# Layer 0 cross attention on eight cores: the query projection at the front of a turn, the value transposes between two halves of attending, the query copies ahead of the exponentials

## The diff under test

The order of work within a turn changes on PE and ACT; no operation is added, removed or resized. On PE the projection of the queries of tile t+2 moves from between the two parts of the scores to the front of the turn, ahead of the first part and of the output product, and the order of the banks follows (`USES`). The transposes of the values of tile t move from ahead of the second phase of attending to between its two halves. On ACT the four copies of the queries move ahead of the first exponential of the turn.

```diff
-    USES = (("y", -2), ("q", 2), ("k", 2), ("v", 0), ("va", 0), ("vb", 0))
+    USES = (("q", 2), ("y", -2), ("k", 2), ("v", 0), ("va", 0), ("vb", 0))
...
# PE
                 for t in cross.TURNS[2:]:
+                    if cross.real(t + 2):
+                        project_q(t + 2)
                     if cross.real(t + 1):
                         cross_scores(t + 1, 0)
                     if cross.real(t - 2):
                         cross_output(t - 2)
-                    if cross.real(t + 2):
-                        project_q(t + 2)
                     if cross.real(t + 1):
                         cross_scores(t + 1, 1)
                     if cross.real(t + 2):
...
                         cross_attend(t - 1, 0, 1)
                     if cross.real(t):
                         cross_turn_probs(t)
+                    if cross.real(t - 1):
+                        cross_attend(t - 1, 1, 0)
                     if cross.real(t):
                         turn_v(t)
                     if cross.real(t - 1):
-                        cross_attend(t - 1, 1, 0)
                         cross_attend(t - 1, 1, 1)
...
# ACT
                 for t in cross.TURNS[2:]:
-                    if cross.real(t + 1):
-                        cross_exps(t + 1, 0)
                     if cross.real(t + 2):
                         keep_q(t + 2)
                     if cross.real(t + 1):
+                        cross_exps(t + 1, 0)
                         cross_exps(t + 1, 1)
                     if cross.real(t + 2):
                         keep_k(t + 2)
```

## The program it belongs to

```python
def _L0_xattn_ref(x, cond, Wq, bq, Wk, bk, Wv, bv, Wo, bo):
    B, C, T = x.shape                      # 32, 64, 512
    H, W = (HEADS, WINDOW)                 # 8, 16
    q = _pointwise(Wq, bq, x)
    k = _pointwise(Wk, bk, cond)
    v = _pointwise(Wv, bv, cond)
    k = jnp.pad(k, ...); v = jnp.pad(v, ...)
    k_win = k[:, :, idx].reshape(B, H, hd, T, W)
    v_win = v[:, :, idx].reshape(B, H, hd, T, W)
    dots = jnp.einsum('bhdt,bhdtw->bhtw', qh, k_win) * scale
    attn = jax.nn.softmax(dots, axis=-1)
    out = jnp.einsum('bhtw,bhdtw->bhdt', attn, v_win)
    return _pointwise(Wo, bo, out.reshape(B, C, T))

x = _layernorm(x + _L0_attn_ref(x, ...))
x = _layernorm(x + _L0_xattn_ref(x, ctx_4096, ...))
x = _layernorm(x + _L0_ffn_ref(x, ...))
...                                        # layer 1: attention, cross attention, feed-forward
```

## Baseline

| what | value |
|---|---|
| time before, median of 3 runs | 1321.65 us (1315.43 to 1402.76) |
| the profiled execution, its own time | 1320.61 us |
| span of its slowest core (the one shown) | 1318.7 us; all cores 1296.0 to 1318.7 us |
| PE busy | 1081.6 us, 82% |
| DVE busy | 991.6 us, 75% |
| ACT busy | 663.6 us, 50% |
| POOL busy | 394.3 us, 30% |
| granted PE clock, mean of the core | 0.866 |

### One profiled run, no edit

One profiled execution on the slowest core, in us unless ns is written; L12 is line 12 of the kernel. 1 busy time (PEld: TensorE's weight loads), 2 busy tenths in 40 slices (PEclk: granted clock), 3 DMA queues, 4 the chain that ended last, 5 costly groups with the idle time before them and its releaser, 6 DMA issues. The chain is left out here.

```text
span 1318.7 us, 34377 instructions; the slowest of 8 cores (1296.0 to 1318.7 us)
## 1 busy us (share of the span) xinstructions
PE 1081.6 (82%) x15002; PEld 680.6 (52%) x15002; DVE 991.6 (75%) x1462; ACT 663.6 (50%) x962; POOL 394.3 (30%) x285
## 2 busy tenths in 40 slices
PE   2798989888998889995699999987538999966477
PEld 1455655555666666663344444433415666624454
DVE  2778888866688878875777479989963589869754
ACT  2456556564556655653222279879922444423121
POOL 0455555541333234333000022214720011114411
PEclk9899999998989998977799999996758888867579
DMA  5111111121121211101210022252437367502100
GB/s 147 49 34 49 51 51 39 39 92 39 43 73 58 73 43 57 52 11 46 68 33 17 1 96 100 94 182 96 152 67 227 96 188 201 164 26 52 53 10 17
DMA packets 55378, 98.51 MB, mean 75 GB/s; under 512 B 14428, under 2 KB 17596, under 8 KB 53852
## 3 DMA queue, kind: packets, MB, share of 16 engines
q1 hardware_dynamic: 55228, 96.31, 23.6%
HBM read 75.58 MB, written 20.71 MB: 73 GB/s over the span
## 5 line engine op out<-in xcount | busy, mean ns | idle before, releaser
L1799 PE MATMUL f0g_ps_w<-f0x_xqT,f0u_wgu 128*128 128x512 f16 (+1 forms) x1056 | 232.6, 381 | 6.4 <-ACT f0g_up L1861 5.1
L1799 PEld LDWEIGHTS f0g_ps_w<-f0x_xqT,f0u_wgu 128*128 128x128 f16 (+1 forms) x1056 | 105.5, 101 | 128.9 <-ACT f0g_up L1861 7.5
L1420 POOL TENSOR_TENSOR a_pr<-a_pr,a_cross_rs 128x1024 f32<-128x1024 f32 x32 | 60.5, 1910 | 151.0 <-DVE a_cross_rs L1296 151.0
L2078 POOL TENSOR_SCALAR f_inner<-f0g_gate_count,f0g_gate_par 128x512 f32<-128x512 uint16 (+1 forms) x44 | 33.7, 767 | 214.4 <-ACT f0g_gate_count L1851 214.4
L1135 ACT ACTIVATE a_pr<-a_sc 128x1024 f32<-128x1024 f32 x32 | 33.8, 1058 | 106.6 <-DVE a_sc L1286 106.6
L921 PEld LDWEIGHTS a_ps_s<-a_kp,a_full 32*64 32x64 f32 x4096 | 71.5, 145 | 29.4 <-issue 29.4
L921 PE MATMUL a_ps_s<-a_kp,a_full 32*64 32x32 f32 x4096 | 76.5, 228 | 12.1 <-issue 12.1
L809 PE MATMUL a_ps_qkv<-a_w_all,f0w_wd 128*128 128x512 f16 (+1 forms) x384 | 69.3, 339 | 14.9 <-DVE f0w_wd L57 14.9
L1282 DVE TENSOR_REDUCE a_cross_mx<-a_ps_s 128x32 f32<-128x1024 f32 x32 | 39.1, 1222 | 44.5 <-PE a_ps_s L921 44.3
L1840 ACT ACTIVATE f_inner<-f0g_ps_w 128x512 f32<-128x512 f32 (+1 forms) x44 | 26.3, 597 | 90.4 <-PE f0g_ps_w L1799 90.4
L1964 DVE TENSOR_REDUCE f0g_gate_ends<-f_inner 128x1 f32<-128x512 f32 (+1 forms) x44 | 30.1, 684 | 45.5 <-ACT f_inner L1840 45.3
(11 more groups left out here) (337 smaller groups left out, 2726.8 us busy)
## 6 DMA issues: line engine op xcount, KB each, us to landing
up_scratch<-f0g_up SPq DMA_DIRECT2D x40, 256.0 KB, 2.4
f0x_xqT<-up_scratch SPq DMA_DIRECT2D x10, 1024.0 KB, 4.8
x_after<-a_xn SPq DMA_DIRECT2D x32, 256.0 KB, 2.3
h_stage<-in_latent_q SPq DMA_DIRECT2D x8, 1024.0 KB, 8.9
h_stage<-in_latent_o SPq DMA_DIRECT2D x8, 1024.0 KB, 9.6
a_xt<-in_x SPq DMA_DIRECT2D x16, 256.0 KB, 2.7
a_xt<-x_after SPq DMA_DIRECT2D x16, 256.0 KB, 2.7
f0u_xg<-x_after SPq DMA_DIRECT2D x16, 256.0 KB, 2.6
```

The costliest lines, as they stand in the source:

```text
L1420: nc.gpsimd.tensor_tensor(part, part, cross.per_row(cross.rs, g).unsqueeze(2).broadcast_to([P, 2 * cross.SLOTS, cross.SPAN]), ALU.mult).th ...
L1799: mm = pe.matmul(ps_w[0:r, bank, :], wgu[:, a, m, c, it * P:it * P + r], xqT[:, g, b, c, :], start=(c, a, b) == products[0], stop=(c, a, b ...
```

## Timing with the edit

Run time went up by 0.83%.

The kernel after takes 1337.13 us (median of 42 runs) against 1326.53 us for the kernel before on the same chips (42 runs). The ratio is 1.0083, with a 95% interval from 1.0058 to 1.0109: 0.8% slower, about 11 us. The profiled execution took 1338.64 us; the spans of its cores are 1309.7 to 1336.7 us.

The account below looks back on a forecast made before the run. The change was taken to act only in layer 0's cross attention, 295 of 1319 us, with PE busy nearly throughout and closely coupled to DVE. 12 + 4 - 7 gave about 9 us slower, 1328 us, 8 times in 10 between 1305 and 1346.

Parts of the forecast that it names:

- The total: Whole kernel: about 9 us slower, 1328 us from a base near 1319 us; chance of staying within 2%: 0.84.
- The transposes would no longer cover the wait for the picking: Second phase of attending, layer 0 cross attention: 1.04 us more in each of 11 turns, about 0.3 us in four others.
- The queries in front would gain 7 us and cost 4 us: PE's turn: removed waits gain 6 to 8 us; VectorE's later start on scores costs 0.3 us net in 15 turns.
- The 7 us: TensorE waits said to fall away: value projection for query copies, 4.7 us; output product, 3.2 us; counted as 6 to 8.
- the cost of 4 us: First part of the scores comes 1.02 us later; VectorE gives back part before the second part; 0.3 us net per turn.
- The 44 us that VectorE waited for scores: VectorE's 44.3 us of waits, part of them ahead of the second part, where the late start would be partly given back.
- The ScalarE copies moved into idle time: Query copies on ACT move into time in which it was idle; their order is worth nothing by itself.
- The strongest way to the other side: Where PE alone sets the turn, transposes cost nothing; removed waits and a steadier PE clock leave 1308 us.

## Looking back

### Why the prediction was right in its total and wrong in its shares

**The main cause.** Within a turn of the cross attention, TensorE, VectorE and ScalarE wait for one another in a ring: VectorE's picking of each head's columns after the first phase of attending (`own_heads`), second phase of attending, first part of the scores, VectorE's maxima and differences of both parts, exponential, first heads, picking again. The change puts the query projection (1.1 us) and the value transposes (1.1 us) into this ring, between the picking and the first part of the scores; before, the transposes ran while VectorE picked, and the projection came behind the first part. In one turn at full granted clock the kernel before takes 16.5 us, and VectorE begins on the first part without waiting; the kernel after takes 18.6 us, and VectorE waits 2.3 us there. With the queries moved alone the turn takes 17.5 us, with the transposes moved alone 17.2 us; a turn six later takes 16.9 to 17.7 us before, 18.0 us with either part alone and 19.1 us with both. TensorE's and VectorE's own work in the first of these turns hardly changes (VectorE 14.96 and 14.86 us, TensorE 16.09 and 16.44 us). Over the 15 turns of the stage the loss is on average 0.9 us a turn, 14 us as a mean of the cores of the profiled executions, and in the whole time 0.83%, 11 us.

A lower clock does not explain it. In the profiled execution of the kernel after the stage had a granted clock of 0.87, against 0.90 before, but over the 29 compared executions of the kernel after the mean granted clock of the program was 0.880, against 0.881 in 44 of the kernel before that were measured beside the experiments, and the mean span of a core was 1317.6 against 1306.6 us: 11 us longer at the same clock.

**The total.** Forecast: 9 us slower, 1328 us, within 2%. Measured: ratio 1.0083 (1.0058 to 1.0109), about 11 us, a median of 1337 us against 1327 for the kernel before on the same chips. Side and size held. That the size came within 2 us is luck, for the transposes were priced too high and the queries had the wrong sign, and the two errors cancel.

**The transposes would no longer cover the wait for the picking, about 12 us.** The mechanism holds: between 280 and 620 us TensorE's wait for the picking went from 5.9 to 17.9 us (mean of the cores), and on top of the queries the transposes cost 1.1 us in the turn at full clock; with the picking of the first phase left out that cost was gone, 17.47 us against 17.46 us for the queries alone, though this also took 1.2 us of VectorE's work from the turn. As a price in time the 12 us were too much. With the transposes moved alone the wait rose to 15.2 us, yet the kernel took 0.9984 (0.9940 to 1.0028) of the time before. On top of the queries' 0.48%, they account for some 0.35% of the 0.83%, about 5 us, with an uncertainty as large as that. They were counted at the full price in 11 of 15 turns, but at a granted clock of 0.80 they put only 0.1 to 0.2 us on the turn that they lengthen by 1.1 us at full clock: TensorE is busy there for 19.51 of 19.53 us with the transposes alone, and a wait has little left to hold up.

**The queries in front would gain 7 us and cost 4 us, a net gain of 3 us.** This is the step that failed. Moved alone, they made the kernel 1.0048 times as long (1.0005 to 1.0090), a loss of 6 us. The 7 us were waits of TensorE, and most of them did go: up to the last scores its matmuls stood idle 6.8 us ahead of the value projection and the output product before, and 0.5 us with the queries moved; but 2.6 us of new wait came ahead of the query projection, for its bank. They were counted as time won, and no time came of them: in the profiled executions the stage took 272.3 us with the queries moved alone and 271.9 us before (standard errors 1.6 and 1.3). The mechanism behind the cost of 4 us, a late start of VectorE that it partly gives back ahead of the second part, is in the traces. With the queries moved alone VectorE's wait ahead of the first part rose by 9.1 us over the stage and the one ahead of the second part fell by 14.0 us; with both parts moved the one rose by 21.9 us and the other fell by 14.2 us. In the turns at full clock there was little to give back: in the one shown VectorE had no wait ahead of the second part before, from the first maximum to the next picking it took 9.62 us before and 9.42 us after, and the queries cost 0.9 us. The 44 us that VectorE waited for scores in the stage lie in other turns of that core; a total over a stage does not say in which.

**The ScalarE copies moved into idle time would be worth nothing by themselves.** They were not tried apart from the projection.

**The strongest way to the other side**, TensorE alone setting the turn, was seen in the turns at a lower clock only, and for the transposes only (0.1 to 0.2 us at a granted clock of 0.80).

**What occupancy did not show.** The Trainium skill, page "Perfetto Trace Analysis", section "Identifying the Most-Contended Engine", says to optimize the engine with the highest occupancy first, and to judge TensorE by its weight loads and its share of the peak rate and not by its busy matmuls. In the turn of the kernel before that was VectorE, with 14.96 of 16.54 us, against 11.78 us of weight loads on TensorE. This case's trace agrees only in part: VectorE had little idle time there, but what lengthened the turn by 2.06 us was a dependency ring through three engines, while VectorE's busy time fell by 0.10 us and TensorE's matmuls gained 0.35 us. (ScalarE's went from 9.72 to 11.56 us, as the longer window takes in all four query copies.) The same page's "Optimization Strategy", to look for the gap, the semaphore that ended it and what would make that dependency start sooner, fits the ring. With the first heads moved ahead of two copies of ScalarE (0.67 and 0.68 us), the turn at full clock fell from 18.6 to 17.6 us. The trace of that turn thus agrees with the rule, though the whole time (1.0056, 1.0003 to 1.0110) doesn't separate this kernel from the kernel after.

**What stays open.** Why the transposes moved alone cost nothing in all. In the profiled execution the granted clock of the stage was 0.94 (mean of the cores) against 0.90 before and 0.87 after, and over the compared executions that of the whole program was 0.887 in 11, against 0.882 in 17 of the kernel before on the same chip, with mean core spans of 1305.3 and 1305.8 us. In these executions a core's span falls by some 0.78 us for each 0.001 of clock; by that, an estimate, the transposes alone would cost about 3 us at an equal clock. Whether the order of work brought that clock was not tried. The queries alone took 6 us more in the whole time, but their stage in the profiled execution was no longer than before (272.3 and 271.9 us, at a stage clock of 0.90 in both), so where those 6 us lie is not shown. The two parts together cost 0.83% where their single times (-0.16% and 0.48%) add up to 0.32%; the intervals are too wide to say that this is more than noise. With the picking left out (0.989 and 0.994) the order of after and that of before take the same time within 1%, though one turn at full clock still differs by 1.3 us; the stage's clock was again higher in the order of after (0.94 and 0.90).

### What to carry to other kernels

Before a piece of work is moved between two instructions of an in-order engine, follow the ring of waits through all engines once around a turn, at one and the same turn of the trace, and see whether the new place is in it; a filler is free only where the engine would wait anyway, and a total of waits over a stage doesn't show in which turns that is. A wait that falls away is not yet time won: here 6 us of waits went with the query projection moved alone, and the stage kept its length. When a change has two parts, time each alone: here the total was forecast within 2 us, by luck, while each share was off by some 6 us or more. Bringing one wait of such a ring forward may only move it, as an early picking did: with the picking moved ahead of other work on ScalarE and VectorE, TensorE's wait fell from 17.9 to 4.7 us, VectorE's wait for the first heads rose from 14.3 to 36.1 us, and the kernel got no faster.

### What the runs showed of the hardware that was not expected

At a lower granted clock the same turn of the cross attention was longer by less than the clock alone would make it. With the value transposes moved alone it took 17.23 us on one core at a granted clock of 1.00 and 19.53 us on another at 0.80. Since the clock has the levels of 2.4 and 1.2 GHz, a mean of 0.80 means that 0.4 of the turn, 7.8 us, ran at the lower one; the turn became 2.30 us longer, 0.29 us for each of them. TensorE was busy 3.40 us longer (16.11 and 19.51 us), and 1.10 us of that came out of the time in which it had stood idle (1.12 and 0.02 us). The Trainium skill, page "TensorE: Matmul & The Clock Gate", section "Terms", puts the penalty at the throttled time times one minus the clock's share, which would be 3.9 us here, an estimate from that page; the measured 2.30 us decide, for a turn in which TensorE had idle time to lose. And the kernel with more waits on TensorE was not the one with the lower clock: with the transposes alone TensorE waited 15.2 us for the picking, 5.9 us before, and the stage's granted clock in the profiled executions was 0.94 and 0.90.
